# Biases of a graph-attention batch on VectorE, row statistics and expert choice in pieces

### What does this kernel compute?

```python
xn = layernorm(x)
# attention, 16 heads of 64, causal, on layer_norm(xn, gamma_in)
attn = softmax(mask(q @ k.T));  out = attn @ v
adj = clip(attn + eye, 0, 1);   deg = adj.sum(-1)
feats = v
for l in range(2):
    h = feats @ gnn_w[l] + gnn_b[l]
    feats = gelu(adj @ h / deg + feats)
out = out + feats @ lin_w + lin_b
attn_out = layer_norm(out @ Wo, gamma_out)
# experts on xn: one shared, the best 2 of 8 routed
gates = sigmoid(xn @ Wg);  vals, idx = top_k(gates, 2);  vals /= vals.sum()
ffn = (shared(xn) + sum(vals * expert[idx](xn))) / 3
x + attn_out + ffn
```

### Which lines change?

All biases are added by VectorE, in every batch; GpSimd's `bias_v` and `bias_f1` are gone. In VectorE's tail the first result bias (`bias_f1(b, 0)`) stands right behind the second value bias, and `norm_values(b, 1)` behind the first sum of layer 2. The statistics of attention rows are made for group 0 in the first batch, for groups 1 and 2 in the second, and for group 3 in the third, and GpSimd's powers go with them (in the second batch between the transfers). The second half of the expert choice, which stood behind the first batch's tail in one piece, is cut into four pieces between the last `split_stack` steps.

```diff
@@ GpSimd, batch
                     row_rstd(b, 2)
+                    row_rstd(b, 3)
                     attn_rstd(b, 0)
-                    row_rstd(b, 3)
-                    attn_rstd(b, 1)
-                    attn_rstd(b, 2)
+                if b.kind == "third":
                     attn_rstd(b, 3)
                 if b.kind == "second":
                     need(pool, b, "slots_set", 1)
                     pool.wait_ge(once["zeroed"], 16 * 3)
-                    scatter(range(11))
+                    scatter(range(6))
+                    attn_rstd(b, 1)
+                    attn_rstd(b, 2)
+                    scatter(range(6, 11))
...
-                transfers = b.kind in ("second", "last")
-                if not transfers:
-                    bias_v(0)
                 weigh_values(0)
-                if not transfers:
-                    bias_v(1)
-                    bias_f1(0)
-                    bias_f1(1)
                 weigh_values(1)
@@ ScalarE, norm_xa
-                if b.kind == "first":
-                    need(act, b, "a_shift", 1)
+                need(act, b, "a_shift", {"first": 1, "second": 2}.get(b.kind, 0))
@@ VectorE, batch: the eight pairs
-                    if first and 2 <= s <= 5:
-                        attn_stats(b, s - 2, link)
-                    if transfers and s == 4:
+                    if first and s == 5:
+                        attn_stats(b, 0, link)
+                    if second and s in (2, 3):
+                        attn_stats(b, s - 1, link)
+                    if b.kind == "third" and s == 2:
+                        attn_stats(b, 3, link)
+                    if s == 4:
                         bias_v(b, 0)
...
-                    if first and s == 6:
-                        attn_shift(b)
+                    if first and s == 7:
+                        attn_shift(b, 0)
+                    if second and s == 7:
+                        attn_shift(b, 1)
+                        attn_shift(b, 2)
+                    if b.kind == "third" and s == 4:
+                        attn_shift(b, 3)
@@ VectorE, batch: the tail
-                if transfers:
-                    bias_v(b, 1)
+                bias_v(b, 1)
+                bias_f1(b, 0)
                 norm_layers(b, 1, link)
                 scale_layer1(b, 1, link)
-                norm_values(b, 1, link)
-                if transfers:
-                    bias_f1(b, 0)
                 by(9)
                 bhidden(9)
                 scale_weigh2(b, 0)
                 scale_weigh2(b, 1)
                 sum_layer2(b, 0)
+                norm_values(b, 1, link)
                 by(10)
...
                 by(11)
-                if transfers:
-                    bias_f1(b, 1)
+                bias_f1(b, 1)
                 scale_weigh2(b, 2)
...
                     split_stack(b, p)
-                if first:
-                    choose_second(b, link)
+                    if first and p == 2:
+                        second_gate(b, link)
+                    if first and p == 4:
+                        second_rank(b, link)
+                    if first and p == 5:
+                        second_expert(b, link)
+                    if first and p == 6:
+                        gate_weights(b, link)
```

More of the change, by code:

```diff
@@ L145 @@
 }
-LINKS = {"first": 40, "second": 22, "third": 10, "mid": 10, "last": 19}
+GROUPS = {"first": (0,), "second": (1, 2), "third": (3,)}
+LINKS = {"first": 34, "second": 26, "third": 12, "mid": 10, "last": 19}
 once_in = lambda kind, n: tuple(n if k == kind else 0 for k in KINDS)
@@ L178 @@
     "rx_copied": once_in("first", 4), "ez_done": once_in("first", 2), "r_var": once_in("first", 4),
-    "r_rstd": once_in("first", 4), "r_normed": once_in("first", 4), "a_var": once_in("first", 4), "a_rstd": once_in("first", 4),
-    "a_shift": once_in("first", 1), "ranked": once_in("first", 1),
+    "r_rstd": once_in("first", 4), "r_normed": once_in("first", 4), "a_var": (1, 2, 1, 0, 0), "a_rstd": (1, 2, 1, 0, 0),
+    "a_shift": (1, 2, 1, 0, 0), "ranked": once_in("first", 1),
     "slots_set": once_in("second", 1), "rank_copied": once_in("second", 1),
@@ L607, in attn_rstd @@
             def attn_rstd(b, g):
-                need(pool, b, "a_var", g + 1)
+                need(pool, b, "a_var", GROUPS[b.kind].index(g) + 1)
                 at = slice(4 * g, 4 * g + 4)
@@ L681, in batch @@
                 chained = 0 if b.kind == "first" else 1
[L683 to L701, removed]
                 def weigh_values(hf):
@@ L1125, in attn_stats @@
             def attn_stats(b, g, link):
-                need(dve, b, "r_normed", g + 1)
+                need(dve, b, "r_normed", g + 1 if b.kind == "first" else 0)
                 for n in range(4 * g, 4 * g + 4):
@@ L1135, in attn_stats, with attn_shift @@
                                 ALU.add).then_inc(sem["a_var"], 1)
-            def attn_shift(b):
-                need(dve, b, "a_rstd", 4)
-                V.scalar_tensor_tensor(out=a_shift[:], in0=a_mv[:, :, 0], scalar=-1.0, in1=a_rstd[:],
+            def attn_shift(b, g):
+                need(dve, b, "a_rstd", GROUPS[b.kind].index(g) + 1)
+                at = slice(4 * g, 4 * g + 4)
+                V.scalar_tensor_tensor(out=a_shift[:, at], in0=a_mv[:, at, 0], scalar=-1.0, in1=a_rstd[:, at],
                                        op0=ALU.mult, op1=ALU.mult).then_inc(sem["a_shift"], 1)
@@ L1153, in choose_best, with second_gate, second_rank, second_expert @@
                 link(V.tensor_tensor(o1, r1, bc(p1, EXPERTS), ALU.is_equal))
-            def choose_second(b, link):
-                ranks = rank[:].unsqueeze(1).to_broadcast([P, TILES, EXPERTS])
+            def second_gate(b, link):
                 link(V.scalar_tensor_tensor(out=rg, in0=o1, scalar=-4.0, in1=gates, op0=ALU.mult, op1=ALU.add))
                 link(V.tensor_reduce(v2, rg, AX_X, ALU.max))
+            def second_rank(b, link):
+                ranks = rank[:].unsqueeze(1).to_broadcast([P, TILES, EXPERTS])
                 link(V.tensor_tensor(rm, rg, bc(v2, EXPERTS), ALU.is_equal))
                 link(V.tensor_tensor(r2, rm, ranks, ALU.mult))
+            def second_expert(b, link):
                 link(V.tensor_reduce(p2, r2, AX_X, ALU.max))
@@ L1164, in choose_second, with gate_weights @@
                                 ALU.add).then_inc(sem["ranked"], 1)
+            def gate_weights(b, link):
                 link(V.tensor_tensor(p1, v1, v2, ALU.add))
@@ L1315, in batch @@
                 second = b.kind == "second"
-                transfers = second or last
                 bhidden = lambda s: [block_hidden(b, n) for n in block_at(b.kind, 2, s)]
```

### What did one profiled run look like?

The page is one execution under the profiler, slowest core; times in us unless marked ns, Lnnn a source line. Parts: engine busy times, 40 slices in busy tenths (PEclk is TensorE's granted clock), DMA queues, the critical chain, the costliest instruction groups (busy, mean ns, idle before and its releaser), DMA issues.

```text
span 624.0 us, 13799 instructions
## 1 busy us (share of the span) xinstructions
PE 550.6 (88%) x4574; PEld 493.6 (79%) x4574; DVE 469.0 (75%) x1525; ACT 432.4 (69%) x1247; POOL 272.1 (44%) x195
## 2 busy tenths in 40 slices
PE   3789777797799999999999999999999999999754
PEld 3678667686688989798988989788888989888643
DVE  4799976876767776777767778678676786767985
ACT  4687654597478876887568875777857876599631
POOL 3454850278942444014611255024350246837860
PEclk9999997999799999999999999999999999999998
DMA  7424000011023214013040221203131130114201
GB/s 234 149 74 86 19 1 2 9 60 45 9 77 93 69 44 120 9 51 99 18 123 10 77 73 48 85 19 102 44 97 33 51 99 18 35 28 110 73 1 35
DMA packets 51989, 37.90 MB, mean 61 GB/s; under 512 B 6224, under 2 KB 49616, under 8 KB 51664
## 3 DMA queue, kind: packets, MB, share of 16 engines
q1 hardware_dynamic: 49296, 32.04, 18.3%
q0 software_dynamic: 2048, 4.20, 2.4%
q10 hardware_dynamic: 576, 0.79, 0.4%
HBM read 25.73 MB, written 9.18 MB: 56 GB/s over the span
## 4 chain that ended last, share of the span: by engine, by line
PE 42%; DVE 23%; ACT 14%; issue 13%; POOL 7%; DMA 0%; DVEq 0%; POOLq 0%; ACTq 0%
ACT work L776 6%; PE psum L1473 5%; PE psum L1475 4%; PE psum L1474 4%; PE psum L1599 4%; POOL rows L649 4%; PE psum L1584 3%; DVE negmax L1044 3%; PE psum L1504 3%; DVE work L1041 3%; PE psum L1592 3%; PE psum L1560 2%; PE psum L1510 2%; PE psum L1562 2%; PE psum L1561 2%
## 5 line engine op out<-in xcount | busy, mean ns | idle before, releaser
L776 ACT ACTIVATE work<-work,negmax 128x128 f32<-128x128 f32 (+1 forms) x256 | 114.1, 450 | 36.6 <-DVE negmax L1044 36.4
L1064 DVE COPY_PREDICATED work<-ident,D 128x512 f32<-128x512 uint32 x64 | 54.4, 850 | 22.1 <-issue 21.9
L1560 PE MATMUL psum<-vh,et 128*128 128x130 f32 x256 | 51.9, 284 | 19.4 <-ACT vh L786 9.1
L1056 DVE TENSOR_TENSOR of_t_lo<-psum,of_t_hi 128x512 fp32r<-128x512 f32 x64 | 42.8, 689 | 27.5 <-ACT of_t_hi L851 27.3
L708 POOL TENSOR_TENSOR vh<-vh,mx 128x1024 f32<-128x1024 f32 x16 | 40.1, 2506 | 53.2 <-DVE mx L1079 53.1
L631 POOL TENSOR_TENSOR rstd<-var_eps,minus_half 128x2 f32<-128x2 f32 x7 | 5.0, 712 | 128.9 <-DVE var_eps L982 128.9
L1560 PEld LDWEIGHTS psum<-vh,et 128*128 128x128 f32 x256 | 38.8, 190 | 25.7 <-issue 15.1
L851 ACT CAST of_t_hi<-psum 128x512 fp32r<-128x512 f32 x64 | 36.0, 589 | 32.8 <-PE psum L1599 32.7
L781 ACT COPY et<-psum 128x384 f32<-128x384 f32 x128 | 56.0, 500 | 0.4 <-PE psum L1556 0.4
L1041 DVE CUSTOM_DVE_ANT_0 work<-psum,mask 128x256 f32<-128x256 f32 x128 | 53.7, 419 | 0.0
L1556 PE MATMUL psum<-ident,work 128*128 128x128 f32 x384 | 52.6, 273 | 1.0 <-DVE work L1064 1.0
(11 more groups left out here) (238 smaller groups left out, 1862.5 us busy)
## 6 DMA issues: line engine op xcount, KB each, us to landing
blk<-in_L_ffn_We SPq DMA_DIRECT2D x117, 128.0 KB, 2.2
xb<-xs SPq DMA_DIRECT2D x39, 64.0 KB, 1.8
ys_rows<-yb SPq DMA_DIRECT2D x39, 64.0 KB, 1.6
xs<-f SPq DMA_DIRECT2D x2, 1024.0 KB, 5.6
x_in<-in_L_attn_x SPq DMA_DIRECT2D x8, 128.0 KB, 2.2
res<-yx SPq DMA_DIRECT2D x7, 128.0 KB
blk<-res SPq DMA_DIRECT2D x7, 128.0 KB
out<-blk SPq DMA_DIRECT2D x7, 128.0 KB, 1.9
```

The costliest lines, as they stand in the source:

```text
L776: nc.scalar.activation(e, e, ACT.Exp, bias=negmax[:, h, t:t + 1], scale=1.0, accum_out=D[:, h, t:t + 1]).then_inc(sem["exp_done"], 1)
L1056: V.tensor_tensor(of_t[1][:, p % STACKS, :], bank("stack", p, b.kind), plain(of_t[0][:, p % STACKS, :]), ALU.subtract).then_inc(sem["stack ...
L1064: V.copy_predicated(ex[:, r:r + 2, 0:3:2, :], ident[:].bitcast(U32).unsqueeze(1).unsqueeze(1).to_broadcast([P, 2, 2, P]), bc(D[:, 2 * p:2 ...
L1560: pe.matmul(dst[:, 0:VHW], et[:, i, 0:P], vh[:, 0, i, :], start=True, stop=True)
```

### How fast was the old version?

| | before |
|---|---|
| measured | 625.25 us (625.15 to 626.92) |
| profiled execution, its own time | 625.76 us |
| its span | 624.0 us |
| TensorE (PE) matmul busy | 550.6 us, 88% |
| VectorE (DVE) busy | 469.0 us, 75% |
| ScalarE (ACT) busy | 432.4 us, 69% |
| GpSimd (POOL) busy | 272.1 us, 44% |
| chain that ended last | PE 42%, DVE 23%, ACT 14%, issue 13%, POOL 7% |

### What did the forecast say?

First batch bound by VectorE; middle batches by TensorE in the middle and VectorE, ScalarE, TensorE hand-over at head and tail. Terms -6.5 + 4 + 1.5 gave 1 us faster: 624 us, range 616 to 632 us.

### Faster or slower?

Run time went down by 0.8%.

The changed kernel took 620.79 us (median of 4 runs, 619.87 to 621.74) against 625.2 us before: a ratio of 0.992, with a 95% interval of 0.9897 to 0.9942. It is 4.4 us faster; the prediction was 624 us, in a range of 616 to 632 us.

A forecast was written before the change was run, and what follows sets the result against it.

The forecast's parts named there:

- 4 us lost in the tails of the third and the four middle batches: Third and four middle batches: head saves about 1 us, tail sum ends about 1.8 us later; net about 0.8 us lost each.
- 1.5 us lost from the row statistics: Second and third batches take over the statistics: 2 us lost, partly given back by the second batch's value norms; 1.5 net.
- half a sentence: Second batch: its value norms leave the path, which gives back part of the 2 us lost to the statistics.
- The first batch saves 6 to 7 us: First batch: three statistics groups leave, the chooser's long stretches go, four biases of about 1.2 us come; 6 to 7 us saved.
- The tail of a middle batch loses 1.8 us to the second result bias: Middle batch's tail: second result bias, ahead of layer-2 scaling beside GpSimd's weighing, takes 1.2 to 2.2 us; sum about 1.8 later.
- The head of a middle batch gains 1 us: Middle batch's head: negmax's 1.8 us stretch goes, VectorE pays 1.2 us for the bias, partly in a gap; about 1 us saved.

### Why the prediction's range held and its sum was wrong

The prediction said 624 us, 1 us faster, as a sum of three terms: 6 to 7 us gained in the first batch, 4 us lost in the tails of the third and the four middle batches, and 1.5 us lost from the row statistics that the second and third batches take over. The time, 620.79 us, lay in its range, but this was luck in good part. In the profiled runs the first batch gained 1.0 us and not 6.5, and the five others lost 0.2 us in all and not 4, so that two errors of 5.5 and 3.8 us cancelled for the most part. The second batch gained 1.25 us, where the sum has a loss. And the last batch, which the sum doesn't have, gave 2.5 us, more than half of the gain.

**The main cause is the order of VectorE's tail in the last and second batches: the value norms behind the first layer-2 sum, and the first result bias ahead.** There VectorE had the biases already, and only the order changed. With that order alone put into the kernel before, it took 621.29 us (ratio 0.992), the whole gain; with the old order put back into the last batch alone, the changed kernel took 624.17 us, and its last batch 71.07 us instead of 68.58. The prediction gave the second batch half a sentence and the last one none.

How it works is read from the last batch's tail, where VectorE goes from one operation to the next with hardly a gap while GpSimd weighs values in steps of about 2 to 3 us. From the second value bias to the end of the second layer-2 sum VectorE took 20.14 us before (584.27 to 604.41) and 17.63 us after (582.55 to 600.18): the 2.5 us. A sum, a bias or one of the small norms that meets a GpSimd step already under way waits until that one ends. The layer-2 scalings, which read PSUM, took 1.27 to 1.29 us a pair, GpSimd at work or not, and the norms' reciprocal 0.24 us. The second result bias before was issued at 596.33 us and ended at 599.26, 1.08 us after GpSimd's step ended at 598.18; alone it takes 1.22 us. GpSimd's next step then took 2.90 us instead of 1.92. So the engines took turns, and small operations between the large ones paid for a whole step of the other: two norms that take 0.18 and 0.17 us alone took 1.61 and 1.84 us. Behind the first layer-2 sum only one of them meets GpSimd (1.88 us); and since the norms release GpSimd's second half, that half now starts behind the second result bias, which takes 1.22 instead of 2.93 us. The new order has a price as well: the layer-1 sum now meets GpSimd's first step and takes 2.82 us instead of 1.22. With the norms alone moved, the last batch took 68.99 us, so the norms are 2.1 of its 2.5 us; the kernel as a whole took 623.63 us (ratio 0.9968, against 0.992 with both moves), so the earlier result bias counts as well.

The Trainium skill, page "SBUF — State Buffer", section "SBUF: two separate sides", says that VectorE and GpSimd share one pair of ports as an exclusive lock: a GpSimd operation, or a VectorE operation with two inputs in SBUF (or in a mode that uses both ports), keeps it for the whole instruction if it starts first, and the other one is blocked. The turns above agree with it. One row doesn't, as read by recorded starts: in the second batch after, a sum that was issued at 150.87 us, 0.24 us ahead of GpSimd's step, ended at 156.00 us, 1.1 us after GpSimd's second step had ended; it took 5.13 us. It is no accident of one run: the sum took 5.12 or 5.13 us in all four profiled kernels in which it was issued 0.24 us ahead of that step.

**"The first batch saves 6 to 7 us": the step that was sized wrong.** It saved 1.0 us from the first mask operation to the output. VectorE had no gap from 38 to 83 us, and the prediction took this for the bound. But from 42 to 55 us the chain that ended last ran on TensorE, so that most of the statistics taken away lay beside it. Counted from that first mask operation, the first gelu came 1.5 us earlier and the one of the second half 4.0 us; then the second result bias, which took 1.91 us there, held the first stack, for which TensorE waited 2.7 us instead of 0.8, and the chooser's pieces between the stack splits took about 1 us more (from the last gelu to the output 8.4 us before, 9.4 after, and 8.4 with the statistics and the chooser put back). The 3.1 us that the chooser had stood behind the tail did go, but they are found in the second batch, whose first gelu came 4.2 us earlier. That batch lost most of this again in its tail, where the 5.13 us sum stood on the chain that ended last. With statistics and chooser put back, the kernel took 623.81 us; with the biases put back instead, 622.63 us; with neither part and the order alone, 621.29 us. Each of the two parts alone cost time and both together about nothing, though differences of 1 to 2 us are near the intervals of these runs.

**"The tail of a middle batch loses 1.8 us to the second result bias": right.** Between ScalarE's copy of the turned (transposed) rows and its second gelu 6.15 us passed before and 7.85 us after, 1.7 more; that bias took 2.31 us and stood on the chain that ended last.

**"The head of a middle batch gains 1 us": half of it.** From output to the first gelu it was 44.3 us before and 42.4 after, 1.9 us less. So the middle batches ended 0.1 us shorter each, where 0.8 us longer was forecast; their head and tail cancel. The third batch did lose 0.7 us (71.83 to 72.50), and not by the statistics: with the biases back on GpSimd and the statistics left where they are, it took 71.79 us.

The tail's loss is not simply to be had back, though: with the second result bias given back to GpSimd alone the kernel took 618.81 us, but the middle batches stayed at 73.25 us in the mean. The sum behind the bias now met GpSimd (2.2 instead of 1.2 us), so that two of the four batches gained only 0.7 to 0.8 us on that mean. In the other two TensorE's granted clock fell to a mean of 0.69 and 0.74 over 4 us of the stacks, part of them at 1.2 GHz instead of 2.4.

### What carries over to other kernels?

Where VectorE and GpSimd both work on SBUF, the order of VectorE's small operations is a cost of its own: here an operation of 0.2 us took 1.6 to 1.9 us when it had to wait for GpSimd's step. So put it where GpSimd is idle, or where nothing that matters waits behind it, and let it release GpSimd's next work only when VectorE's own large operation is already under way. Moving the biases from one engine to the other changed little by itself here; count which operations meet, in every batch whose order changes, the last one first, since nothing behind it can take a gain back. A busy engine without gaps isn't the bound of a stage until the chain of waits runs through it.

### What did the runs show of the hardware that was not expected?

A single VectorE sum of 1.2 us took 5.13 us beside three GpSimd steps in a row, through two of which it waited, and it did so in four kernels. Why a sum that is recorded ahead of the first step loses to two of them stays open.

And the clock: in the run with the second result bias back on GpSimd, TensorE was busy 1.96 of 3 us, waiting for the second gelu, and the granted clock was then 0.69 in the mean over the next 4 us (part of them at 1.2 GHz instead of 2.4), which brought a middle batch from 72.5 to 74.0 us. That run had it in two of the four middle batches and in the third batch (0.67). The other two had nearly the same gap: TensorE's wait ahead of the stack was 1.0 to 1.1 us in all five, and where TensorE had been busy 2.06 of 3 us the clock stayed at 1.00. Why it strikes one and not the other stays open.
